# Order of the attention stage: last keys, first product, first own tile

## The chip, the cores and the metric

The kernel runs on the 8 cores of one Trainium2 chip. Each core computes 256 of the 2048 output rows; the cores exchange nothing. The metric is the device time of the slowest core in microseconds. Five engines work side by side on a core, each through its own queue in order: TensorE (PE, products and transposes), VectorE (DVE), ScalarE (ACT), GpSimd (POOL) and SyncE (SP). They meet at semaphores only.

## What is computed

A block of two expert layers with an attention between them, all in fp32 accuracy:

```python
x = x + 0.5 * _L0_ffn_ref(_layernorm(x), w1, b1, w2, b2, wr, br)
x = x + _L0_attn_ref(_layernorm(x), W)
x = x + 0.5 * _L0_ffn_ref(_layernorm(x), w1, b1, w2, b2, wr, br)

# attention, x is (2, 1024, 128)
scores = einsum('btd,bsd->bts', x, x) * scale
probs = softmax(scores)
vacuum_mask = probs < 0.01
vac_sum = where(vacuum_mask, probs, 0).sum(-1)
sparse = where(vacuum_mask, 0, probs); sparse /= sparse.sum(-1) + 1e-9
out = einsum('bts,bsd->btd', sparse, x) + 0.01 * einsum('btd,od->bto', broadcast(vac_sum), W)

# expert layer: 4 experts of width 512, top 2 by a router, exact gelu
```

## The kernel before

Each core holds all 1024 tokens of its batch as 8 tiles of 128 rows; its own two tiles are tiles 0 and 1. The first expert layer is computed for all 8 tiles, the attention and the second expert layer for the two own tiles alone (`OT` = 2). The change lies between the two layers.

**Keys in three parts.** `PARTS` splits the keys into tiles 0 to 3 (part 0), tiles 4 and 5 (part 1, "keys 4 and 5") and tiles 6 and 7 (part 2, `END`, "last keys"), in the order in which the first layer finishes them. For each part, DVE or ACT normalises the rows (`aN`, L913, L746), PE transposes them (`normed_T`, L556), ACT copies the transpose to SBUF (`aT_copy`, L673) and PE multiplies it with the query tile q (`scores(c, q)`, L566). ACT takes the exponential of each block with its row sum (`exp`, L755). `SCORE_ORDER` is PE's order of the six blocks, `EXP_ORDER` is ACT's.

**Threshold and kept scores.** For each query tile DVE adds the row sums (`early_sum`, L1118; `threshold`, L1124) and keeps the exponentials above the threshold piece by piece (`keep`, L1131; `PIECES`: three pieces for tile 0, of 2, 2 and 4 key tiles, two pieces of 4 for tile 1). PE transposes each piece (`kept_T`, L573), ACT copies it (`keptT_copy`, L673), PE multiplies it with the normalised rows (`attend`, L583) into one bank per query tile. DVE's small sums (`full_sum`, `kept_sums`, L1138 to L1154) give the factors, `attention_vacuum` (L1159) and `attention_out` (L1166) add the two results to the row tile X.

**Into the second layer.** `own_norm_start` takes the statistics of the finished own tile, POOL the inverse root (L861), DVE normalises (L913), PE transposes (`x_T`, L497, parts `OWN_PART` and `OWN_PART + 1`), ACT copies the transpose (`x_hi`: `own_xT`, then the rounded `own_hi`), DVE forms the low part (`x_lo`, L929). PE does the first three units of the expert layer ahead, one own tile at a time, straight from `own_xT` (`own_ups`, L424; ACT's `early_gelu`, L709), then the router products (`own_logits`, L517) and the rest (`up`, L404 to L410; `rows_down`, L445).

The order on each engine is written out by hand. The places that matter: PE's list from `scores` to `own_ups(1)`; ACT's list, where `keptT_copy(0, 0)` stands ahead of the last exponential; DVE's list from `threshold(0)` to `router_rank(OWN_G)`. `attend(q, 0)` waits for all six exponentials, since the second tile's product goes to the bank in which the last scores were.

Of the kernel before, what the change touches and what calls it, by code (L numbers as in the profile page):

```python
# [11 lines left out]
P = 128  # L12
# [8 lines left out]
OT = 2  # L21
# [13 lines left out]
def build(nc, data, out):  # L35
# [4 lines left out]
    N = NT * P  # L40
# [82 lines left out]
    with ExitStack() as ctx:  # L123
# [141 lines left out]
        def xT_ps_of(part):  # L265

            bank = (prep_ps[:], y_ps[:, 2, :], prep_ps[:], y_ps[:, 1, :], y_ps[:, 1, :])[part]
            return bank[:, 0:X_PARTS[part][1] * P]
# [14 lines left out]
        def part_of(part, transposed):  # L283

            first, n = X_PARTS[part]
            return transposed[:, first * P:(first + n) * P]
# [27 lines left out]
            bank = (y_ps[:, 0, :], prep_ps[:])[q] if c == END else h_ps[:, OT * q + c, :]  # L314
            return bank[:, 0:PARTS[c][1] * P]

        SCORE_ORDER = [(c, q) for c in range(NPART) for q in range(OT)]
        EXP_ORDER = [(0, 0), (0, 1), (1, 0), (END, 0), (1, 1), (END, 1)]

        def scored(c, q):  # L320
# [7 lines left out]
        def piece_count(q, i):  # L328

            return len(PIECES[0]) * q + i + 1  # L330
# [52 lines left out]
        def _(pe):  # L383
# [105 lines left out]
            def x_T(part):  # L489

                first, n = X_PARTS[part]
                if part == OWN_PART - 1:
                    pe.wait_ge(router, 2)
                tiles_before = first if part < OWN_PART else NT + first
                for t in range(n):
                    pe.wait_ge(ffn_norm.y_done, tiles_before + t + 1)
                    last = transpose(xT_ps_of(part)[:, t * P:(t + 1) * P], ffn_normed[:, first + t, :], ident[:])  # L497
                last.then_inc(xT_ps, 1)
# [60 lines left out]
            def scores(c, q):  # L559

                pe.wait_ge(aT_done, c + 1)
                if c < END:
                    pe.wait_ge(h_gelu, FFN1_UNITS - NBUF + OT * q + c + 1)
                    if OT * q + c == END_BANK:
                        pe.wait_ge(gated, OWN_SHARE)
                mm(scores_at(c, q), aT[:, q * P:(q + 1) * P], aT[:, keys(c)], start=True, stop=True).then_inc(score_ps, 1)  # L566
# [6 lines left out]
                    last = transpose(piece_ps(q, i)[:, at - first:at - first + P], kept[:, q, at:at + P], ident[:])  # L573
                last.then_inc(keptT_ps, 1)

            def attend(q, i):
                pe.wait_ge(keptT_done, piece_count(q, i))
                first, end = PIECES[q][i]
                if i == 0:
                    pe.wait_ge(w_sum_done, 1)  # L580
                    pe.wait_ge(exp_done, OT * NPART)
                for at in range(first, end, P):
                    last = mm(att_ps(q), keptT[:, q, at:at + P], aN[:, at // P, :], start=(at == 0), stop=(at + P == N))  # L583
                if end == N:
                    last.then_inc(att_ps_done, 1)
# [47 lines left out]
                scores(c, q)  # L633
            normed_T(1)
            W_row_sums()
            for q in range(OT):
                scores(1, q)
            normed_T(END)
            for q in range(OT):
                scores(END, q)  # L640
            kept_T(0, 0)
            kept_T(0, 1)
            attend(0, 0)
# [3 lines left out]
            attend(0, 2)  # L647
            kept_T(1, 1)
            attend(1, 0)
            attend(1, 1)  # L650

            x_T(OWN_PART)
            own_ups(0)
            x_T(OWN_PART + 1)
            rows_bank_free(OWN_SHARE)
# [15 lines left out]
        def _(act):  # L671
            def copy(dst, src):
                return nc.scalar.activation(dst, src, ACT.Copy)  # L673
# [25 lines left out]
            def early_gelu(u, t):  # L699

                _, _, ks, _, n, _ = UNITS[u]
                b = u % NBUF
                if t < OT - 1:
                    act.wait_ge(own_up, u - FFN1_UNITS + 1)
                else:
                    act.wait_ge(h_up, u + 1)
                for i, k in enumerate(ks):
                    cols = slice(i * n + t * P, i * n + (t + 1) * P)
                    last = nc.scalar.activation(h_full[:, b, cols], h_ps[:, b, cols], ACT.Gelu, bias=b1_col[:, k:k + 1])  # L709
                last.then_inc(own_gelu if t < OT - 1 else h_gelu, 1)  # L710

            def x_hi(part):
                act.wait_ge(xT_ps, part + 1)
                if part < OWN_PART:
                    copy(part_of(part, xT_hi), xT_ps_of(part)).then_inc(xT_hi_done, 1)
                else:
                    t = part - OWN_PART
                    copy(part_of(part, own_xT), xT_ps_of(part)).then_inc(own_xT_done, 1)
                    act.wait_ge(own_xT_done, t + 1)
                    copy(part_of(part, own_hi), part_of(part, own_xT)).then_inc(xT_hi_done, 1)  # L720

            def tanh(g):
                act.wait_ge(router, router_ops(g + 1) - 1)
# [34 lines left out]
            def keptT_copy(q, i):  # L758
                act.wait_ge(keptT_ps, piece_count(q, i))
                first, end = PIECES[q][i]  # L760
                copy(keptT[:, q, first:end], piece_ps(q, i)).then_inc(keptT_done, 1)
# [48 lines left out]
            exp(1, 0)  # L810
            exp(END, 0)
            exp(1, 1)
            keptT_copy(0, 0)
            exp(END, 1)
            for i in range(1, len(PIECES[0])):
                keptT_copy(0, i)
            for i in range(len(PIECES[1])):
                keptT_copy(1, i)
            load_gelu_table()
            x_hi(OWN_PART)  # L820
            for u in range(OWN_AHEAD):
                early_gelu(FFN1_UNITS + u, 0)
            x_hi(OWN_PART + 1)
            for u in range(OWN_AHEAD, OWN_EARLY):
                early_gelu(FFN1_UNITS + u, 0)
            for u in range(OWN_EARLY):
                early_gelu(FFN1_UNITS + u, 1)
                if u == OWN_TANH:
                    tanh(OWN_G)
# [67 lines left out]
        def _(dve):  # L897
# [12 lines left out]
            def normalise(norm, dst, part, first, n):  # L910
                dve.wait_ge(norm.rstd_done, part)
                for t in range(first, first + n):
                    ve.tensor_scalar(dst[:, t, :], X[:, t, :], norm.mean_var[:, t, 0:1], norm.rstd[:, t:t + 1],  # L913
                                     ALU.subtract, ALU.mult).then_inc(norm.y_done, 1)

            def shift_of_norm():

# [244 lines left out]
            def attention_out(q):  # L1162
                dve.wait_ge(att_vac, q + 1)
                dve.wait_ge(att_small[q], 7)
                dve.wait_ge(att_ps_done, q + 1)
                ve.scalar_tensor_tensor(out=X[:, q, :], in0=att_ps(q), scalar=inv_den[:, q:q + 1], in1=X[:, q, :],  # L1166
                                        op0=ALU.mult, op1=ALU.add).then_inc(att_out, 1)
# [114 lines left out]
            kept_sums(0)  # L1282
            attention_vacuum(0)
            keep(1, 1)
            attention_out(0)
            own_norm_start(0)
            full_sum(1)
            kept_sums(1)
            attention_vacuum(1)
            normalise(ffn_norm, ffn_normed, OWN_PART + 1, 0, 1)  # L1290
            attention_out(1)
            own_norm_start(1)
            x_lo(OWN_PART)
            normalise(ffn_norm, ffn_normed, OWN_PART + 2, 1, 1)
            router_rank(OWN_G)
            x_lo(OWN_PART + 1)
            router_choice(OWN_G)
# [53 lines left out]
```

## Time and profile before

| | us |
|---|---|
| median of 3 runs | 94.37 (94.36 to 94.37) |
| the profiled execution | 94.38 |
| its span, slowest core (core 3) | 92.6 |
| spans of the other cores | 90.3 to 92.0 |

| core 3 | busy us | share of span | instructions |
|---|---|---|---|
| PE | 85.8 | 93% | 489 |
| DVE | 64.7 | 70% | 222 |
| ACT | 57.8 | 62% | 126 |
| POOL | 20.5 | 22% | 33 |

A row of a timeline or chain begins with its start in us from the start of the span and its duration; "128x256 f32 x2" is the shape and the number of instructions. In brackets stands how long the engine was idle before it, and who released it. The granted clock (PEclk) is 1.00 at 2.4 GHz and 0.50 at 1.2 GHz, and lies between where a window holds some of both.

### The profile page before, as it was taken

Reading aid. Unit: us, or ns where it says so; the run is one execution under the profiler, and the core shown is the slowest. Engines: PE = TensorE matmul, PEld = TensorE weight load, DVE = VectorE, ACT = ScalarE, POOL = GpSimd, SP = SyncE. Lnnn points to the kernel's source line nnn. Section 1 sums busy time; section 2 is a strip of 40 time slices with the busy share of each in tenths; the row PEclk is TensorE's granted clock in tenths of the full one; section 3 lists DMA queues with packets and bytes.
Section 4 is the critical chain, followed back from the end, with each engine's and each line's share of the span. In section 5 each row is a group of like instructions: output and inputs, shape, how many; then the busy total and the mean of one; then the engine's idle time right before and its main releaser. Section 6 shows DMA issues by size and latency. Waiting matters only on the chain.

```text
span 92.6 us, 1487 instructions; the slowest of 8 cores (90.3 to 92.6 us)
## 1 busy us (share of the span) xinstructions
PE 85.8 (93%) x489; PEld 72.5 (78%) x489; DVE 64.7 (70%) x222; ACT 57.8 (62%) x126; POOL 20.5 (22%) x33
## 2 busy tenths in 40 slices
PE   3999999999999999999999999996579979999990
PEld 3777998857688888888888989954369959999980
DVE  2564559779979995989989789962486482785241
ACT  0713998548787777769686657466442588786400
POOL 5140450910000484825230013070000021000000
PEclk9999999999999999999999999999975999999999
DMA  2979920008500017600000000000000000000001
GB/s 50 192 227 305 296 97 0 0 18 234 219 0 4 0 28 234 198 0 0 0 0 7 0 0 0 0 0 0 0 4 7 0 0 0 0 0 7 0 0 57
DMA packets 2719, 5.05 MB, mean 55 GB/s; under 512 B 536, under 2 KB 1432, under 8 KB 2456
## 3 DMA queue, kind: packets, MB, share of 16 engines
q1 hardware_dynamic: 2136, 4.56, 17.7%
q10 hardware_dynamic: 576, 0.41, 1.6%
q8 instruction: 4, 0.07, 0.4%
q14 instruction: 3, 0.02, 0.1%
HBM read 4.80 MB, written 0.16 MB: 54 GB/s over the span
## 4 chain that ended last, share of the span: by engine, by line
PE 89%; DVE 4%; ACT 3%; issue 1%; DVEq 0%
PE y_ps L445 11%; PE h_ps L410 10%; PE h_ps L404 10%; PE h_ps L407 9%; PE h_ps L590 6%; PE y_ps L484 6%; PE y_ps L481 6%; PE y_ps L486 6%; PE y_ps L485 6%; PE h_ps L424 3%; PE h_ps L566 3%; PE y_ps L583 3%; PE h_ps L573 2%; PE prep_ps L510 1%; PE h_ps L445 1%
## 5 line engine op out<-in xcount | busy, mean ns | idle before, releaser
L1024 DVE TENSOR_TENSOR h_lo<-h_ps,h_hi 128x512 fp32r<-128x512 f32 x22 | 15.1, 686 | 3.2 <-ACT h_ps L696 2.9
L692 ACT ACTIVATE h_hi<-h_ps,w_in_sb 128x512 fp32r<-128x512 f32 x17 | 11.7, 690 | 7.1 <-PE h_ps L410 7.0
L404 PE MATMUL h_ps<-xT_hi,w_hi 128*128 128x512 f32 (+1 forms) x40 | 15.6, 391 | 0.0
L696 ACT ACTIVATE h_full<-h_ps,w_in_sb 128x256 f32<-128x256 f32 (+1 forms) x28 | 12.3, 496 | 4.7 <-PE h_ps L410 4.7
L696 ACT ACTIVATE h_ps<-h_ps,w_in_sb 128x512 f32<-128x512 f32 x22 | 14.5, 657 | 0.8 <-PE h_ps L410 0.8
L410 PE MATMUL h_ps<-xT_lo,w_hi 128*128 128x512 f32 (+1 forms) x40 | 14.2, 356 | 0.0
L407 PE MATMUL h_ps<-xT_hi,w_lo 128*128 128x512 f32 (+1 forms) x40 | 13.9, 348 | 0.0
L445 PE MATMUL y_ps<-w_raw,h_full 128*128 128x128 f32 x88 | 11.2, 275 | 0.0
L445 PEld LDWEIGHTS y_ps<-w_raw,h_full 128*128 128x128 f32 x88 | 10.5, 191 | 0.0
L484 PE MATMUL y_ps<-h_hi,w_lo 128*128 128x512 f32 x22 | 9.1, 414 | 0.2 <-issue 0.2
L404 PEld LDWEIGHTS h_ps<-xT_hi,w_hi 128*128 128x128 f32 x40 | 7.5, 188 | 1.9 <-issue 0.5
L410 PEld LDWEIGHTS h_ps<-xT_lo,w_hi 128*128 128x128 f32 x40 | 7.5, 187 | 1.8 <-DVE xT_lo L929 0.7
L407 PEld LDWEIGHTS h_ps<-xT_hi,w_lo 128*128 128x128 f32 x40 | 7.5, 188 | 1.6 <-issue 0.5
L485 PE MATMUL y_ps<-h_lo,w_hi 128*128 128x512 f32 x22 | 8.7, 396 | 0.0
L486 PE MATMUL y_ps<-h_hi,w_hi 128*128 128x512 f32 x22 | 8.7, 396 | 0.0
L843 POOL TENSOR_TENSOR w_lo<-w_in_sb,w_hi 128x512 fp32r<-128x512 f32 x3 | 3.9, 1288 | 17.9 <-DVE y_sum L1038 12.6
L590 PE MATMUL h_ps<-warm 128*128 128x512 f32 x13 | 5.9, 625 | 1.5 <-DVE warm L1175 1.5
L861 POOL TENSOR_TENSOR ffn_rstd<-ffn_mean_var,neg_half 128x2 f32<-128x2 f32 (+2 forms) x5 | 3.6, 716 | 16.5 <-DVE ffn_mean_var L907 16.5
L1086 DVE SCALAR_TENSOR_TENSOR X<-y_ps,row_gates,X 128x128 f32<-128x128 f32 x11 | 3.4, 343 | 4.2 <-PE y_ps L445 3.9
L481 PE MATMUL y_ps<-h_full,w_raw 128*128 128x256 f32 (+1 forms) x20 | 6.1, 421 | 0.0
L848 POOL TENSOR_TENSOR w_lo<-w_raw,w_hi 128x512 fp32r<-128x512 f32 x4 | 5.1, 1284 | 3.6 <-DVE ffn_normed L913 3.2
L590 PEld LDWEIGHTS h_ps<-warm 128*128 128x128 f32 x13 | 4.0, 326 | 2.3 <-DVE warm L1175 1.5
(156 smaller groups left out, 167.2 us busy)
## 6 DMA issues: line engine op xcount, KB each, us to landing
gate_all<-gate_dram SPq DMA_DIRECT2D x2, 1024.0 KB, 5.9
w_raw<-data SPq DMA_DIRECT2D x4, 256.0 KB, 8.6
w_in_sb<-data SPq DMA_DIRECT2D x3, 256.0 KB, 8.8
X<-data SPq DMA_DIRECT2D x2, 128.0 KB, 2.9
X<-data SPq DMA_DIRECT2D x1, 256.0 KB, 8.3
w_in_sb<-data ACTq DMA_DIRECT2D x1, 136.0 KB, 4.4
w_in_sb<-data ACTq DMA_DIRECT2D x1, 128.0 KB, 2.8
const_in<-data ACTq DMA_DIRECT2D x1, 70.0 KB, 6.4
```

What stands on the lines that cost most here:

```text
L404: mm(ps, hi, hi_x, start=True, stop=False)
L407: mm(ps, lo, hi_x, start=False, stop=False)
L410: last = mm(ps, hi, lo_x, start=False, stop=True)
L445: last = mm(rows_ps(share, t), h_full[:, u % NBUF, i * n + t * P:i * n + (t + 1) * P], w2_raw[:, k, :], start=(k % HT == 0 and (t == 0 or ...
L481: last = mm(ps, w2_raw[:, k, :], h_full[:, b, cols], start=start, stop=stop)
L484: mm(ps, w2_lo[:, k, :], hi, start=start, stop=False)
L485: mm(ps, w2_hi[:, k, :], lo, start=False, stop=False)
L486: last = mm(ps, w2_hi[:, k, :], hi, start=False, stop=stop)
L590: mm(h_ps[:, NBUF - 1, :], warm[:, 0:P], warm[:], start=True, stop=True)
L692: nc.scalar.activation(h_hi[:, b, cols], h_ps[:, b, cols], ACT.Gelu, bias=b1_col[:, k:k + 1])
L696: last = nc.scalar.activation(full[:, b, cols], h_ps[:, b, cols], ACT.Gelu, bias=b1_col[:, k:k + 1])
L1024: ve.tensor_tensor(h_lo[:, b, :], h_ps[:, b, :], h_hi[:, b, :], ALU.subtract).then_inc(h_lo_done, 1)
```

## The change

PE transposes the last keys ahead of the scores of keys 4 and 5, and then takes the four remaining blocks tile by tile. The first product of tile 0 waits for the bank of the W row sums only; the wait for all exponentials stays with tile 1. In tile 1's second piece, the transpose of the first own tile is put ahead of the last of the four products. ACT does all six exponentials ahead of the copies of kept scores. The copy of the first own tile's transpose goes from ACT to DVE (`first_own_copy`); ACT's copy of the second stands between the second and third early unit, and both rounding copies (`own_round`) behind them. On DVE `full_sum(1)` goes ahead of `attention_out(0)`, `attention_vacuum(1)` behind the new copy, and the first `x_lo` behind the second tile's normalisation. No products are added only to keep PE busy.

```diff
--- before.py
+++ after.py
@@ -314,7 +314,7 @@
             bank = (y_ps[:, 0, :], prep_ps[:])[q] if c == END else h_ps[:, OT * q + c, :]
             return bank[:, 0:PARTS[c][1] * P]
 
-        SCORE_ORDER = [(c, q) for c in range(NPART) for q in range(OT)]
+        SCORE_ORDER = [(0, q) for q in range(OT)] + [(c, q) for q in range(OT) for c in range(1, NPART)]
         EXP_ORDER = [(0, 0), (0, 1), (1, 0), (END, 0), (1, 1), (END, 1)]
 
         def scored(c, q):
@@ -573,12 +573,12 @@
                     last = transpose(piece_ps(q, i)[:, at - first:at - first + P], kept[:, q, at:at + P], ident[:])
                 last.then_inc(keptT_ps, 1)
 
-            def attend(q, i):
-                pe.wait_ge(keptT_done, piece_count(q, i))
-                first, end = PIECES[q][i]
+            def attend(q, i, *part):
+                first, end = part or PIECES[q][i]
+                if first == PIECES[q][i][0]:
+                    pe.wait_ge(keptT_done, piece_count(q, i))
                 if i == 0:
-                    pe.wait_ge(w_sum_done, 1)
-                    pe.wait_ge(exp_done, OT * NPART)
+                    pe.wait_ge(*((w_sum_done, 1) if q == 0 else (exp_done, OT * NPART)))
                 for at in range(first, end, P):
                     last = mm(att_ps(q), keptT[:, q, at:at + P], aN[:, at // P, :], start=(at == 0), stop=(at + P == N))
                 if end == N:
@@ -633,11 +633,9 @@
                 scores(c, q)
             normed_T(1)
             W_row_sums()
-            for q in range(OT):
-                scores(1, q)
             normed_T(END)
-            for q in range(OT):
-                scores(END, q)
+            for c, q in SCORE_ORDER[OT:]:
+                scores(c, q)
             kept_T(0, 0)
             kept_T(0, 1)
             attend(0, 0)
@@ -647,9 +645,10 @@
             attend(0, 2)
             kept_T(1, 1)
             attend(1, 0)
-            attend(1, 1)
-
+            attend(1, 1, N // 2, N - P)
             x_T(OWN_PART)
+            attend(1, 1, N - P, N)
+
             own_ups(0)
             x_T(OWN_PART + 1)
             rows_bank_free(OWN_SHARE)
@@ -711,13 +710,16 @@
 
             def x_hi(part):
                 act.wait_ge(xT_ps, part + 1)
-                if part < OWN_PART:
-                    copy(part_of(part, xT_hi), xT_ps_of(part)).then_inc(xT_hi_done, 1)
-                else:
-                    t = part - OWN_PART
-                    copy(part_of(part, own_xT), xT_ps_of(part)).then_inc(own_xT_done, 1)
-                    act.wait_ge(own_xT_done, t + 1)
-                    copy(part_of(part, own_hi), part_of(part, own_xT)).then_inc(xT_hi_done, 1)
+                copy(part_of(part, xT_hi), xT_ps_of(part)).then_inc(xT_hi_done, 1)
+
+            def own_copy(t):
+                act.wait_ge(xT_ps, OWN_PART + t + 1)
+                copy(part_of(OWN_PART + t, own_xT), xT_ps_of(OWN_PART + t)).then_inc(own_xT_done, 1)
+
+            def own_round(t):
+                act.wait_ge(own_xT_done, t + 1)
+                part = OWN_PART + t
+                copy(part_of(part, own_hi), part_of(part, own_xT)).then_inc(xT_hi_done, 1)
 
             def tanh(g):
                 act.wait_ge(router, router_ops(g + 1) - 1)
@@ -810,19 +812,18 @@
             exp(1, 0)
             exp(END, 0)
             exp(1, 1)
-            keptT_copy(0, 0)
             exp(END, 1)
-            for i in range(1, len(PIECES[0])):
-                keptT_copy(0, i)
-            for i in range(len(PIECES[1])):
-                keptT_copy(1, i)
+            for q in range(OT):
+                for i in range(len(PIECES[q])):
+                    keptT_copy(q, i)
             load_gelu_table()
-            x_hi(OWN_PART)
             for u in range(OWN_AHEAD):
                 early_gelu(FFN1_UNITS + u, 0)
-            x_hi(OWN_PART + 1)
+            own_copy(1)
             for u in range(OWN_AHEAD, OWN_EARLY):
                 early_gelu(FFN1_UNITS + u, 0)
+            for t in range(OT):
+                own_round(t)
             for u in range(OWN_EARLY):
                 early_gelu(FFN1_UNITS + u, 1)
                 if u == OWN_TANH:
@@ -912,6 +913,11 @@
                 for t in range(first, first + n):
                     ve.tensor_scalar(dst[:, t, :], X[:, t, :], norm.mean_var[:, t, 0:1], norm.rstd[:, t:t + 1],
                                      ALU.subtract, ALU.mult).then_inc(norm.y_done, 1)
+
+            def first_own_copy():
+
+                dve.wait_ge(xT_ps, OWN_PART + 1)
+                ve.tensor_copy(part_of(OWN_PART, own_xT), xT_ps_of(OWN_PART)).then_inc(own_xT_done, 1)
 
             def shift_of_norm():
 
@@ -1282,16 +1288,17 @@
             kept_sums(0)
             attention_vacuum(0)
             keep(1, 1)
+            full_sum(1)
             attention_out(0)
             own_norm_start(0)
-            full_sum(1)
             kept_sums(1)
+            normalise(ffn_norm, ffn_normed, OWN_PART + 1, 0, 1)
+            first_own_copy()
             attention_vacuum(1)
-            normalise(ffn_norm, ffn_normed, OWN_PART + 1, 0, 1)
             attention_out(1)
             own_norm_start(1)
+            normalise(ffn_norm, ffn_normed, OWN_PART + 2, 1, 1)
             x_lo(OWN_PART)
-            normalise(ffn_norm, ffn_normed, OWN_PART + 2, 1, 1)
             router_rank(OWN_G)
             x_lo(OWN_PART + 1)
             router_choice(OWN_G)
```

## Rows read from the trace of the kernel before

**Rows 1.** The list of cores: span and mean granted clock, cores 0 and 3.
```profile
core 0: 90.8 us, clock 1.000
...
core 3: 92.6 us, clock 0.980
```

**Rows 2.** Windows of core 3: length; PE, PEld, DVE, ACT, POOL busy; PEclk; DMA.
```profile
64.00:68.00 4.00, 2.28 (x11) 1.14 (x9) 2.01 (x9) 2.22 (x10) 0.00 (x0) 1.00 0.00 0
68.00:72.00 4.00, 3.74 (x19) 3.77 (x20) 2.71 (x13) 1.09 (x5) 0.00 (x0) 0.57 0.03 6
...
76.00:80.00 4.00, 4.00 (x35) 3.99 (x36) 1.68 (x9) 2.83 (x11) 0.54 (x1) 1.00 0.00 0
80.00:88.00 8.00, 8.00 (x72) 8.00 (x72) 4.55 (x20) 5.42 (x16) 0.00 (x0) 1.00 0.01 2
```

**Rows 3.** Chain of waits of core 3, attention's products (start, us, what).
```profile
68.26 1.04 PE y_ps L583 x4
...
72.94 0.36 DVE X L1166
```

**Rows 4.** Chain of waits of core 0, the same steps.
```profile
68.05 0.68 PE y_ps L583 x4
...
71.15 0.36 DVE X L1166
```

**Rows 5.** Timeline of core 0, scores of the last keys (start us, us, engine, line).
```profile
62.34 0.35 DVE L913 TENSOR_SCALAR aN<-X,att_mean_var,att_rstd 128x128 f32<-128x128 f32 x1 [0.45 <-POOL att_rstd L861]
...
62.59 0.59 ACT L755 ACTIVATE expS<-h_ps 128x512 f32<-128x512 f32 x1
...
64.13 0.38 ACT L673 ACTIVATE aT<-y_ps 128x256 f32<-128x256 f32 x1 [0.86 <-PE y_ps L556]
...
65.30 0.38 ACT L755 ACTIVATE expS<-y_ps 128x256 f32<-128x256 f32 x1 [0.42 <-PE y_ps L566]
...
65.88 0.21 DVE L1124 TENSOR_SCALAR Z_thresh<-Z_part,Z_early 128x1 f32<-128x1 f32 x1 [0.81 <-ACT expS L755]
```

**Rows 6.** Timeline of core 0, kept scores and the exponential behind the first copy.
```profile
67.02 0.74 DVE L1131 SCALAR_TENSOR_TENSOR kept<-expS,Z_thresh 128x512 f32<-128x512 f32 x1
...
67.15 0.38 ACT L673 ACTIVATE keptT<-h_ps 128x256 f32<-128x256 f32 x1 [1.01 <-PE h_ps L573]
...
67.44 0.38 ACT L755 ACTIVATE expS<-prep_ps 128x256 f32<-128x256 f32 x1
...
67.69 0.08 DVE L1131 DVE_READ_ACCUMULATOR kept<-expS,Z_thresh 128x1 f32 x1
...
68.01 0.21 DVE L1124 TENSOR_SCALAR Z_thresh<-Z_part,Z_early 128x1 f32<-128x1 f32 x1 [0.24 <-ACT expS L755]
...
68.48 0.75 DVE L1131 SCALAR_TENSOR_TENSOR kept<-expS,Z_thresh 128x512 f32<-128x512 f32 x1
...
70.07 0.74 DVE L1131 SCALAR_TENSOR_TENSOR kept<-expS,Z_thresh 128x512 f32<-128x512 f32 x1
```

**Rows 7.** Timeline of core 0, a PSUM read by DVE, then the own tiles.
```profile
62.59 0.28 DVE L1113 TENSOR_SCALAR w_sum_all<-y_ps 128x128 f32<-128x128 f32 x1
...
73.11 0.34 DVE L913 TENSOR_SCALAR ffn_normed<-X,ffn_mean_var,ffn_rstd 128x128 f32<-128x128 f32 x1
...
73.50 0.33 PE L497 MATMUL y_ps<-ident,ffn_normed 128*128 128x128 f32 x1
...
73.51 0.35 DVE L1166 SCALAR_TENSOR_TENSOR X<-prep_ps,inv_den,X 128x128 f32<-128x128 f32 x1
...
73.87 0.28 ACT L673 ACTIVATE own_xT<-y_ps 128x128 f32<-128x128 f32 x1 [0.19 <-PE y_ps L497]
...
74.20 1.60 PE L424 MATMUL h_ps<-own_xT,w_in_sb 128*128 128x128 f32 x12 [0.37 <-ACT own_xT L673]
...
75.08 0.35 DVE L913 TENSOR_SCALAR ffn_normed<-X,ffn_mean_var,ffn_rstd 128x128 f32<-128x128 f32 x1 [0.25 <-POOL ffn_rstd L861]
...
75.64 0.27 PE L497 MATMUL y_ps<-ident,ffn_normed 128*128 128x128 f32 x1
```

## The prediction, made before the changed kernel was run

> **What bounds the kernel now.** First the list of cores: the time is that of the slowest core, core 3 with 92.6 us, at a mean clock of 0.980, while core 0 needs 90.8 us at 1.000 [rows 1]. So about 1.8 us of the time is not work but a difference between cores that run the same program. The windows of core 3 say where it lies: from 64 to 68 TensorE (PE) is busy 2.28 of 4 us at the full level (2.4 GHz); from 68 to 72 it is busy 3.74 of 4 us, but the granted clock is 0.57, that is, mostly the lower level (1.2 GHz) [rows 2]. PE stood still a good part of the time before the fall, and the fall landed on the densest part of attention.
>
> Then the chain of waits, on both cores. From the first product of attention to the row that adds the first query tile's result, core 3 needs 72.94 - 68.26 = 4.68 us, core 0 71.15 - 68.05 = 3.10 us [rows 3, 4]. The half clock therefore costs 1.58 us; the other 0.2 us core 3 had lost before (68.26 against 68.05). I work out the change on core 0, whose durations are those of the full clock, and then carry it over to core 3.
>
> Last the timeline of core 0 from 62 to 76 us. It shows a serial stretch in which no engine is full: scores, exponentials (ScalarE, ACT), threshold and kept scores (VectorE, DVE), transposes, copies, products, normalisation of the first own tile, first expert products at L424. From 76 us on PE runs without a gap until its last product (4.00 of 4 us, 8.00 of 8 us) [rows 2], so what reaches PE sooner there ends sooner. All the edits lie in the serial stretch.
>
> **The change, part by part.**
>
> **Last keys transposed before the scores of keys 4 and 5.** Now the copy of the last keys' transpose starts at 64.13, because PE does the scores of keys 4 and 5 first. Its input was there long before: DVE starts the last normalised tile at 62.34, and by the later pair 73.11 to 73.50 a transpose follows 0.39 us behind such a start: 62.73, ready for ACT 0.37 us later (73.50 to 73.87), at 63.10 [rows 5, 7]. ACT is then inside the exponential of 62.59; the next ACT work can start about 0.58 us after it (estimate: its 0.59 us less the overlap), 63.17. The copy moves from 64.13 to 63.17, 0.96 us sooner. The exponential of the last keys, 1.17 us behind (64.13 to 65.30), goes to 64.34, and the threshold, 0.58 us behind that (65.30 to 65.88), to 64.92 [rows 5]. The scores of keys 4 and 5 of the first tile run in PE while ACT copies, so they cost nothing; without that cover it would be one product of the half 1.17 us. The moved transposes issue no DMA.
>
> **First product not behind all exponentials.** Now the last exponential (67.44) stands in ACT's queue behind the first copy of kept scores (67.15), and the first product (68.05) waits for it; so does the second tile's threshold (68.01) [rows 4, 6]. In the new order all six exponentials lie ahead of the copies. The first copy comes 1.27 us after the threshold now (65.88 to 67.15), so it goes to 66.19; a copy of that size holds PE for 0.44 us (0.38 us and the hand-over): the first product starts at 66.63, not 68.05, 1.42 us sooner. DVE: the third piece comes 1.14 us after the threshold (65.88 to 67.02) and holds it 0.67 us (67.02 to 67.69); the second threshold is then at 66.73, the next piece at 67.20 (0.47 behind, 68.01 to 68.48), the last at 68.79 (1.59 behind, 68.48 to 70.07) [rows 6]. The product's own 3.10 us to the adding row then give 69.73. DVE has to finish the last piece (68.79 + 0.67) and the two small steps of the second tile's full sum moved ahead, some 0.34 us (estimate: what is left of the 0.47 us at 68.01 after the threshold), so 69.80. The adding row goes from 71.15 to 69.80: 1.35 us. DVE, not PE, is late next here, by less than 0.1 us.
>
> **First own tile copied by DVE, small sums moved.** From the adding row to normalisation with nothing between takes 75.08 - 73.51 = 1.57 us; for the first tile it takes 1.96 us now (71.15 to 73.11), since the second tile's sums and its vacuum row stand between [rows 4, 7]. With the vacuum row moved behind, normalisation is at 71.37. Transpose and copy follow after 0.39 and 0.37 us: copy at 72.13. PE must be free at 71.76; by my count it has just issued the third of the last four products then, which is why the fourth is moved behind the transpose (0.24 us, in the shadow of the copy). DVE's copy is not in the trace: the nearest row, DVE reading 128x128 from the same memory, is 0.28 us, ACT's copy is 0.28 us too [rows 7]. I take 0.28 us and ACT's hand-over (73.87 to 74.20), bounds 0.25 to 0.45: the first expert products go from 74.20 to about 72.5, 1.7 us sooner. The Trainium skill ("Perfetto Trace Analysis", section "Optimizing Scalar/DVE Operations") speaks against moving this copy: it gives VectorE about 125 ns of access on PSUM and ScalarE about 51 ns; by it the sum would be 0.07 us poorer. The two rows of 0.28 us do not show that difference.
>
> **What this adds.** DVE waits at its copy from 71.7 to 72.1, and the second tile's vacuum row and adding row stand behind it. Copy 0.28 us, vacuum row about 0.3 us (a row of that size, 75.08, takes 0.35 and overlaps): the second adding row is at 72.7, normalisation 1.57 us later at 74.27, not 75.08, and the transpose 0.39 us later at 74.66, not 75.64. PE's expert products end 1.44 us after 72.5 (74.20 to 75.64), at 73.94. So PE now waits 0.7 us for the second tile where today it waits for nothing, and of the 1.7 us only 75.64 - 74.66 = 0.98 us is left. The rounding copies that ACT now does later, and the shift of the router behind the first low part, are about 0.2 us later relative to PE; they end before PE asks for them, because six products lie between. If that cover is gone they cost up to 0.2 us.
>
> **The clock.** Nothing in the change touches it directly, and its cost is the one unknown that no row of this order shows. Bounds: 1.58 us saved (no core falls), or nothing (a core falls as now). By the times above PE is busy about 3.4 of the 4 us from 64 to 68 (estimate: scores until 65.2, the transposes of two pieces some 0.8 us, products from 66.6 on) instead of 2.28 [rows 2]. The gaps that are left, 0.7 us each at most, lie between stretches of work. I take the full 1.58 us, since the fall stood right behind a stretch in which PE was idle for 1.7 of 4 us, and that stretch fills up.
>
> **Sum.** 92.6 - 1.58 - 0.98 = 90.0 us of span on core 3; 0.98 alone puts core 0 at 89.8. The profiled execution took 94.38 us, 1.8 more than its span, and the median is 94.37, so the same 1.8 is added: 91.8 us. The bounds above (copy, router, hand-overs, core 3's 0.2 us of earlier delay) give 91.3 to 92.3.
>
> **Rivals.**
> A. The half clock stays on at least one core, elsewhere in the same attention stretch or on the new 0.7 us wait. For it: core 0 has the same gaps today and does not fall, so the order does not settle it alone. Against it: the fuller stretch. Only the 0.98 us is gained: 93.4 us (93.0 to 93.7).
> B. The clock holds, but the second tile's chain is longer than counted, because DVE is held at its copy behind a later transpose (PE's third product or the threshold steps being 0.3 to 0.6 us late). For it: transpose and products meet within 0.1 us in my count. Result 92.2 to 92.8 us.
> C. Slower: the wait for the second tile makes the clock fall a second time, onto the expert products from 74.7 us on, while the first fall stays. A second half-clock stretch in dense work costs about what the first does, 1.6 us, against 0.98 gained: 95.0 us. It decides from the point where both fall on the same core; one alone gives A. Against it: after 74.7 PE is as full as today.
> D. The change does nothing: the first product still waits, for the copies instead of the exponentials, and the clock falls as now: 94.4 us. Against it: the 0.96 us at ACT's copy is work order alone.
>
> **How the numbers follow.** Forecast 70%, A 14%, B 10%, C 3%, D 3%. The range 91.2 to 93.0 holds forecast and B. Faster by over 0.2% (about what a measurement of this kernel can tell from no change): forecast, A and B less a hundredth for each of the other two, 0.92; same (D) 0.04, slower (C) 0.04.
>
> **What would show it.** Clock: every core's mean clock about 1.0 and slowest and fastest core within 0.8 us. Scores: last keys' copy directly behind the second exponential, first product about 1.4 us sooner on a core of full clock. Own tile: expert products at L424 1.7 us sooner, then a PE gap of about 0.7 us ahead of the second own transpose, released by DVE's normalisation. If that gap is missing the gain is larger; if a core still shows 0.98, A holds. The forecast fails most easily on the clock.

## The result, and the profile after

The changed kernel takes 92.03 us (median of 6 runs, 91.91 to 92.58) against 94.41 us before (94.36 to 94.47). The ratio is 0.976, 95% interval 0.973 to 0.979: faster by 2.4 per cent. The forecast was 91.8 us, range 91.2 to 93.0. Medians and ranges here and below take in every run; the ratios leave out runs that count as slow (over 1.5 per cent above the kernel's fastest, or one half of the chip over 1 per cent longer than the other at a lower clock).

The list of cores of the changed kernel (span, mean granted clock):

```profile
core 0: 89.9 us, clock 1.000
core 1: 90.8 us, clock 1.000
...
core 3: 90.0 us, clock 1.000
```

No core lost any clock, in this or in the five other runs; core 3, which showed 0.980 before [rows 1], is at 1.000. The slowest core is now core 1, for another reason, told below. In the windows of core 0 (columns as in [rows 2]) the stretch from 64 to 68 us is the one that the change fills:

```profile
64.00:68.00 4.00, 3.38 (x21) 2.45 (x20) 3.09 (x15) 2.32 (x11) 0.00 (x0) 1.00 0.02 6
68.00:72.00 4.00, 4.00 (x35) 3.75 (x35) 3.33 (x19) 2.81 (x4) 0.55 (x1) 1.00 0.00 0
72.00:76.00 4.00, 3.23 (x27) 2.85 (x26) 1.74 (x6) 2.41 (x11) 0.54 (x1) 1.00 0.00 0
76.00:80.00 4.00, 4.00 (x36) 4.00 (x36) 3.17 (x18) 3.12 (x12) 0.00 (x0) 1.00 0.00 0
```

PE is busy 3.38 of 4 us from 64 to 68, against 2.28 in [rows 2] on core 3 and 2.07 on core 0; in return a larger hole has come up from 72 to 76 (3.23, before 3.51). The two windows of core 0 in the kernel before:

```profile
64.00:68.00 4.00, 2.07 (x9) 1.08 (x8) 2.01 (x9) 2.44 (x11) 0.00 (x0) 1.00 0.00 0
...
72.00:76.00 4.00, 3.51 (x28) 3.11 (x28) 2.84 (x15) 3.29 (x10) 1.08 (x2) 1.00 0.00 0
```

Where the hole is and who makes it stands in the timeline of core 0 of the changed kernel (start us, us, engine, line; in brackets the idle time before it and its releaser). Its first scores begin at 60.20 us, 0.09 us later than in the kernel before (60.11), so that much is to be taken off each start:

```profile
63.24 0.39 ACT L672 ACTIVATE aT<-y_ps 128x256 f32<-128x256 f32 x1
...
65.00 0.21 DVE L1130 TENSOR_SCALAR Z_thresh<-Z_part,Z_early 128x1 f32<-128x1 f32 x1 [0.70 <-ACT expS L757]
...
66.27 0.79 ACT L672 ACTIVATE keptT<-h_ps 128x256 f32<-128x256 f32 x2 [0.52 <-PE h_ps L573]
...
66.71 0.71 PE L583 MATMUL y_ps<-aN,keptT 128*128 128x128 f32 x4
...
69.84 0.35 DVE L1172 SCALAR_TENSOR_TENSOR X<-y_ps,inv_den,X 128x128 f32<-128x128 f32 x1
...
71.41 0.35 DVE L914 TENSOR_SCALAR ffn_normed<-X,ffn_mean_var,ffn_rstd 128x128 f32<-128x128 f32 x1 [0.17 <-POOL ffn_rstd L862]
...
71.81 0.33 PE L497 MATMUL y_ps<-ident,ffn_normed 128*128 128x128 f32 x1
...
72.18 0.29 DVE L920 COPY own_xT<-y_ps 128x128 f32<-128x128 f32 x1 [0.42 <-PE y_ps L497]
...
72.53 1.60 PE L424 MATMUL h_ps<-own_xT,w_in_sb 128*128 128x128 f32 x12 [0.16 <-DVE own_xT L920]
72.77 0.35 DVE L1172 SCALAR_TENSOR_TENSOR X<-prep_ps,inv_den,X 128x128 f32<-128x128 f32 x1
...
74.34 0.35 DVE L914 TENSOR_SCALAR ffn_normed<-X,ffn_mean_var,ffn_rstd 128x128 f32<-128x128 f32 x1 [0.66 <-POOL ffn_rstd L862]
...
74.74 0.33 PE L497 MATMUL y_ps<-ident,ffn_normed 128*128 128x128 f32 x1 [0.61 <-DVE ffn_normed L914]
```

These answer to [rows 4 to 7]. The copy of the last keys went from 64.13 to 63.24, the threshold from 65.88 to 65.00, the first product (L583) from 68.05 to 66.71, the row that adds the first tile's result (L1172) from 71.15 to 69.84, the first own products (L424) from 74.20 to 72.53. Then the second tile: the last row shows PE waiting 0.61 us for DVE's normalisation, in front of a transpose that before had no wait [rows 7]. Of 1.67 us gained at the first own products 75.64 - 74.74 = 0.90 us are left, 0.99 us with the later start taken off.

The start of the kernel moves from core to core and from execution to execution. To compare kernels without it, I use below the length from the first scores (the first row of L566) to the end of the span, on core 0: 90.8 - 60.11 = 30.7 us before, 89.9 - 60.20 = 29.7 us after. Among the cores of one execution whose clock holds it differs by 0.2 us at most.

### The profile page after: what moved, and what is told of

The parts are those of the page before. It is cut to its first block, busy times and chain, and to the rows that moved or that the text cites. A ratio compares the mean times of both kernels' runs of the same rounds, so it can differ in the third digit from the quotient of the medians.

```text
span 90.8 us, 1487 instructions; the slowest of 8 cores (89.8 to 90.8 us)
## 1 busy us (share of the span) xinstructions
PE 84.5 (93%) x489; PEld 70.5 (78%) x489; DVE 64.7 (71%) x223; ACT 57.6 (63%) x125; POOL 20.5 (23%) x33
## 4 chain that ended last, share of the span: by engine, by line
PE 76%; DVE 7%; DMA 6%; issue 4%; ACT 2%; POOLq 1%; POOL 1%; SPq 0%; DVEq 0%
PE y_ps L445 11%; PE h_ps L410 10%; PE h_ps L404 10%; PE h_ps L407 9%; PE y_ps L484 6%; PE y_ps L481 6%; PE y_ps L486 6%; PE y_ps L485 6%; DMA X<-data 6%; DVE kept L1137 3%; PE h_ps L566 2%; PE h_ps L424 2%; ACT expS L757 1%; PE prep_ps L497 1%; PE prep_ps L510 1%
## 5 line engine op out<-in xcount | busy, mean ns | idle before, releaser
L590 PE MATMUL h_ps<-warm 128*128 128x512 f32 x13 | 5.8, 616 | 1.5 <-DVE warm L1181 1.5
L862 POOL TENSOR_TENSOR att_rstd<-att_mean_var,neg_half 128x1 f32<-128x1 f32 (+2 forms) x4 | 2.8, 706 | 12.7 <-DVE att_mean_var L908 12.7
```

Source lines behind the costliest of these rows:

```text
L862: gp.tensor_tensor(norm.rstd[:, t], norm.mean_var[:, t, 1], neg_half[:, t], ALU.pow).then_inc(norm.rstd_done, 1)
```

## The experiments

Two questions were open. Theory 1 against theory 2: does the clock hold because PE is filled ahead of attention, or is the fall an accident that the order doesn't touch? (One count weighs against the second: in each of the 39 runs of the kernel before that were made beside the experiments one to six cores fell, to a mean clock of 0.982 or less; in the 11 runs of the changed kernel none did.) And theory A against its rival: does the own-tile part of the change earn something, or does the wait that it adds cost more?

**Scores alone.** The kernel before with two edits:

```diff
-        SCORE_ORDER = [(c, q) for c in range(NPART) for q in range(OT)]
+        SCORE_ORDER = [(0, q) for q in range(OT)] + [(c, q) for q in range(OT) for c in range(1, NPART)]
...
-            for q in range(OT):
-                scores(1, q)
             normed_T(END)
-            for q in range(OT):
-                scores(END, q)
+            for c, q in SCORE_ORDER[OT:]:
+                scores(c, q)
```

> Only the last keys' transpose ahead of the scores of keys 4 and 5, and the tile-by-tile score order. Both theories: everything from the threshold to the own tile comes 0.96 us sooner than before (first product at 67.1 instead of 68.05 on core 0), since the last exponential stays behind the first copy. Theory 1 (the clock falls because PE stands still a good part of the time ahead of attention): PE is busy about 2.9 instead of 2.1 of 4 us from 64 to 68 us, no core falls, 94.4 - 0.96 - 1.58 = 91.9 us. Theory 2 (the fall is an accident of the execution that the order does not touch): at least one core still falls, 93.4 us.

Measured: 92.08 us (91.98 to 92.83), ratio 0.975 (0.971 to 0.979), all cores at clock 1.0, 29.7 us from the first scores to the end. One window and two rows of core 0:

```profile
64.00:68.00 4.00, 2.92 (x19) 2.06 (x18) 3.04 (x14) 1.95 (x9) 0.00 (x0) 1.00 0.01 2
```

```profile
66.21 0.38 ACT L753 ACTIVATE expS<-prep_ps 128x256 f32<-128x256 f32 x1
...
66.82 0.68 PE L583 MATMUL y_ps<-aN,keptT 128*128 128x128 f32 x4 [0.53 <-ACT expS L753]
```

PE is busy 2.92 of 4 us, and the clock holds, in all six runs. The first product still waits 0.53 us for the last exponential, but it begins 6.96 us behind the first scores (59.86) instead of 7.94. This one edit alone gives all that the whole change gives: theory 1 as expected, and a first sign that the other parts together bring nothing more.

**First product alone.** The kernel before with

```diff
                 if i == 0:
-                    pe.wait_ge(w_sum_done, 1)
-                    pe.wait_ge(exp_done, OT * NPART)
+                    pe.wait_ge(*((w_sum_done, 1) if q == 0 else (exp_done, OT * NPART)))
...
-            keptT_copy(0, 0)
             exp(END, 1)
-            for i in range(1, len(PIECES[0])):
-                keptT_copy(0, i)
-            for i in range(len(PIECES[1])):
-                keptT_copy(1, i)
+            for q in range(OT):
+                for i in range(len(PIECES[q])):
+                    keptT_copy(q, i)
```

> Only the first product freed from the last exponential, and all exponentials ahead of the copies. The first product goes from 68.05 to about 67.6 (first copy stays at 67.15, plus 0.44), the row that adds the first tile's result from 71.15 to 70.7: 0.46 us sooner. PE busy from 64 to 68 rises only from 2.1 to about 2.4 us. Theory 1: the stretch stays half empty, some cores may still fall, 93.9 us if one does, 92.4 us if none does. Theory 2: 93.9 us.

Measured: 93.37 us (92.42 to 94.77), ratio 0.984 (0.979 to 0.989). In four of the six runs one core fell, to 0.981, in two none did. The list of cores of the profiled one, and the windows of core 4:

```profile
core 0: 90.5 us, clock 1.000
...
core 4: 91.8 us, clock 0.981
```

```profile
64.00:68.00 4.00, 2.54 (x11) 1.46 (x10) 2.21 (x11) 2.58 (x11) 0.00 (x0) 0.91 0.01 2
68.00:72.00 4.00, 4.00 (x26) 4.00 (x26) 2.34 (x12) 1.33 (x3) 0.00 (x0) 0.67 0.02 4
```

One core of eight fell in the profiled execution; the span of the others is 89.9 to 90.7 us. From the first scores to the end it is 30.2 us on core 0, 0.4 us less than before, as worked out (0.46). The stretch stays half empty and the fall stays possible: between theory 1's two numbers. The spread is not the clock's alone: in the slowest run, 94.77, the slowest core had the full clock.

**Both orders, own tile as before.** The two edits above together.

> Score order and freed first product together, own tile as in the kernel before. Theory A (the own-tile part costs time, because the second tile waits behind VectorE's copy): the first own tile's products start about 0.3 us later than in the changed kernel (72.85 on core 0), but the second own transpose follows them without a gap at 74.3 instead of 74.74; 91.6 us, 0.4 us less than the changed kernel. Rival (the own-tile part earns the 0.35 us by which the first own tile comes sooner): 92.4 us. Clock at full level on all cores by theory 1.

Measured: 91.69 us (91.49 to 91.98), ratio 0.969 (0.965 to 0.973); 29.3 us from the first scores (60.43) to the end, 0.4 us less than the whole change. Timeline of core 0:

```profile
72.44 0.35 DVE L1161 SCALAR_TENSOR_TENSOR X<-prep_ps,inv_den,X 128x128 f32<-128x128 f32 x1
...
72.78 0.28 ACT L670 ACTIVATE own_xT<-y_ps 128x128 f32<-128x128 f32 x1 [0.17 <-PE y_ps L497]
...
73.11 1.60 PE L424 MATMUL h_ps<-own_xT,w_in_sb 128*128 128x128 f32 x12 [0.37 <-ACT own_xT L670]
...
74.16 0.35 DVE L908 TENSOR_SCALAR ffn_normed<-X,ffn_mean_var,ffn_rstd 128x128 f32<-128x128 f32 x1 [0.43 <-POOL ffn_rstd L856]
...
74.56 0.33 PE L497 MATMUL y_ps<-ident,ffn_normed 128*128 128x128 f32 x1
```

The first own products begin 12.68 us behind the first scores, 0.35 us later than in the changed kernel (72.53 - 60.20 = 12.33). The second transpose follows them without a wait, 14.13 us behind, where the changed kernel has 14.54; the second tile's adding row (L1161) stands 12.01 us behind, there 12.57. Theory A: the later first tile ends sooner.

**Own tile alone.** The changed kernel with the two edits above undone.

> Only the own-tile part: VectorE's copy, transpose ahead of the last product, small sums and low parts moved; scores and first product as before. Theory A: first own products 0.35 us sooner (73.85 on core 0), second own transpose 0.35 us later (76.0 instead of 75.64), 94.75 us, slower than before by 0.4 per cent. Rival: 94.05 us. The clock falls as before on some core, since the stretch ahead of attention is not touched.

Measured: 94.91 us (94.80 to 95.43), ratio 1.0046 (1.0019 to 1.0072): slower, by about the 0.4 us expected; 31.1 us from the first scores (60.14) to the end on core 0. Its row of the second transpose, and the windows of core 5, whose mean clock is 0.964:

```profile
76.07 0.33 PE L497 MATMUL y_ps<-ident,ffn_normed 128*128 128x128 f32 x1 [0.60 <-DVE ffn_normed L919]
```

```profile
64.00:68.00 4.00, 2.26 (x9) 1.39 (x10) 2.31 (x12) 2.41 (x11) 0.00 (x0) 0.88 0.00 0
68.00:72.00 4.00, 4.00 (x20) 4.00 (x20) 2.67 (x13) 1.09 (x2) 0.00 (x0) 0.50 0.03 6
72.00:76.00 4.00, 3.98 (x27) 3.79 (x26) 1.85 (x10) 2.01 (x4) 0.55 (x1) 0.76 0.00 0
```

The first own products begin at 73.86, 13.72 us behind the first scores and 0.37 sooner than before (14.09), but the wait of 0.60 us is there too, and the second transpose comes 15.93 us behind, 0.40 later than before (15.53): both as theory A has it. Four of eight cores fell; on core 5 the lower level went on from about 67 to 74 us, 33.7 us from the first scores (59.78) to the end. That is not rival C, which lets the second tile's wait bring a second fall: the clock was back before that wait, which comes at about 78 us on this core, and one of the 39 runs of the kernel before has a core at 0.964 too.

**The kernel before, filled.** This decides between the theories on the clock without moving any work:

```diff
+            fill(4)
             kept_T(0, 0)
             kept_T(0, 1)
+            fill(3)
             attend(0, 0)
...
+            def fill(count):
+                for _ in range(count):
+                    mm(y_ps[:, 1, :], warm[:, 0:P], warm[:], start=True, stop=True)
```

> The kernel before, order untouched, with seven products of zeros whose result nobody reads: four between the last scores and the first transpose of kept scores, three between those transposes and the first product, where PE stands still today. Each takes about 0.2 us at the full clock. Theory 1 (PE's standing still lets the clock fall): all cores at clock 1.0, 94.4 - 1.6 = 92.8 us, with the work of every core in the same places as on core 0 before (first product near 68.05 plus at most 0.1). Theory 2 (the fall does not depend on how full PE is): at least one core still near 0.98, 94.4 us or, if the fillers get in the way, up to 94.8.

Measured: 93.07 us (92.82 to 94.22), ratio 0.985 (0.984 to 0.987), every core at clock 1.000, spans 90.4 to 91.3 us. Core 0, window, and the fillers (L590, y_ps) with the first product:

```profile
64.00:68.00 4.00, 3.78 (x18) 2.68 (x19) 2.37 (x12) 2.33 (x11) 0.00 (x0) 1.00 0.00 0
```

```profile
64.94 1.28 PE L590 MATMUL y_ps<-warm 128*128 128x512 f32 x4
...
66.88 0.94 PE L590 MATMUL y_ps<-warm 128*128 128x512 f32 x3
...
67.66 0.67 PE L583 MATMUL y_ps<-aN,keptT 128*128 128x128 f32 x4
```

The first product is 7.95 us behind the first scores (59.71), as before (7.94): the fillers delay nothing and bring no work forward. All that changes is the clock, and 1.3 us go (94.39 in the runs beside it). In the other four runs no core was below 0.998 either; in the slowest, 94.22, the slowest core had the full clock. Theory 2 falls.

**The second tile's wait: vacuum row (`attention_vacuum`) ahead of the copy.**

```diff
-            first_own_copy()
             attention_vacuum(1)
+            first_own_copy()
```

> The changed kernel with one line moved: VectorE does the second tile's vacuum row in the 0.42 us in which it waits for the first own transpose, ahead of its copy and not behind it. Theory A (PE's 0.61 us of waiting ahead of the second own transpose comes from what stands behind VectorE's copy): the second adding row comes 0.3 us sooner, the wait shrinks to about 0.3 us, 91.7 us. Rival (the wait comes from the last product, which was moved behind the transpose): nothing moves, 92.0 us.

Measured: 92.38 us (91.65 to 102.1), where 91.7 was expected; ratio 0.976 (0.973 to 0.979), from four runs of 91.65 to 92.46. That is no gain in time over the changed kernel, and inconclusive as a time: in the profiled execution one core began its first scores 1.8 us behind core 0 (61.92 on core 7). On core 0 the adding row comes at 72.47 and

```profile
72.47 0.35 DVE L1172 SCALAR_TENSOR_TENSOR X<-prep_ps,inv_den,X 128x128 f32<-128x128 f32 x1
...
74.44 0.33 PE L497 MATMUL y_ps<-ident,ffn_normed 128*128 128x128 f32 x1 [0.35 <-DVE ffn_normed L914]
```

the wait shrinks from 0.61 to 0.35 us, 29.5 us from the first scores (60.16) to the end instead of 29.7. Nearly half of the wait came from the vacuum row behind DVE's copy, as theory A has it; the adding row is 0.26 us sooner (12.31 us behind the first scores, not 12.57).

**Copy on ScalarE.** With the copy gone from VectorE, the vacuum row stands in its wait here too:

```diff
-            first_own_copy()
             attention_vacuum(1)
...
             load_gelu_table()
+            own_copy(0)
```

> The changed kernel with the first own copy back on ScalarE, behind its table load, and the vacuum row where VectorE waited. ScalarE is free only at about 72.4 instead of 72.18 us on core 0, so the first own products start 0.2 us later (72.75), but VectorE goes straight on with the second tile: second own transpose at about 74.3 instead of 74.74. Theory A: 91.6 us, 0.4 us less than the changed kernel, though its first own tile is later. Rival (the sooner first own tile is what counts): 92.2 us.

Measured: 91.61 us (91.58 to 92.23), ratio 0.9725 (0.970 to 0.975); the first own products 12.40 us behind the first scores, 0.07 us later than in the changed kernel, not 0.2; 29.5 us to the end. The median is the expected one, the trace is not: the second transpose stands 14.28 us behind the first scores, where the forecast of 74.3 means 14.1. On core 0 (first scores at 60.97):

```profile
73.28 0.35 DVE L1173 SCALAR_TENSOR_TENSOR X<-prep_ps,inv_den,X 128x128 f32<-128x128 f32 x1 [0.48 <-PE prep_ps L583]
...
75.25 0.33 PE L497 MATMUL y_ps<-ident,ffn_normed 128*128 128x128 f32 x1 [0.28 <-ACT h_full L708]
```

PE's wait is down to 0.28 us (the row names ACT; on five other cores it is DVE's normalisation, 0.27 us). But the adding row, 12.31 us behind the first scores, the second transpose and the 29.5 us to the end are the same as with the copy on VectorE and the vacuum row ahead: the copy's place earned nothing more. The adding row now waits 0.48 us for the last product, which the change had moved behind the transpose, and with that product ahead of the transpose it stands at 12.01 (both orders). So the rival of the run before named a real wait too. No run puts this product back by itself; that it makes up the rest of the own-tile part's cost is read from the rows.

**Vacuum row ahead, and one unit's down products in the wait.** The vacuum row as above, and on PE the first down products (`rows_down`) ahead of the second transpose:

```diff
             own_ups(0)
-            x_T(OWN_PART + 1)
             rows_bank_free(OWN_SHARE)
             for u in OWN_FIRST:
                 pe.wait_ge(own_gelu, u - FFN1_UNITS + 1)
                 rows_down(u, range(OT - 1))
+                if u == OWN_FIRST[0]:
+                    x_T(OWN_PART + 1)
```

> The vacuum row ahead of the copy as in the run before last, and PE takes the first unit's down products of the first own tile (0.45 us, its gelu is done by then) ahead of the second own transpose, in the wait. Theory A: the wait is filled or gone, the second round of own products starts about 0.65 us sooner relative to the first tile's adding row (5.7 us behind it, 6.33 in the changed kernel), 91.35 us, below both kernels and below the run with both orders alone. Rival (the second transpose and its copy then come later and the router products wait for them): 91.7 us, no gain over the vacuum row alone.

Measured: 92.12 us (91.94 to 93.04), ratio 0.978 (0.974 to 0.981), where 91.35 was expected: a miss. But from the first scores to the end it was 29.2 us on core 0, and the slowest two cores had their first scores at 60.9. So it was run once more beside the changed kernel, the two orders alone and a variant with the copy on ScalarE.

> The changed kernel, unaltered, on the same chip as the next three, to compare them with. From the first scores to the end 29.7 us on every core, as in its first profile; 91.9 to 92.1 us, the spread coming from the start of the kernel (the first scores begin between 60.1 and 61.1 us there).

> Both orders without the own-tile part, again beside the changed kernel. Theory A (the own-tile part costs): 29.3 us from the first scores to the end on every core, 0.4 us less than the changed kernel, 91.6 us. Rival (the earlier difference of the medians lay in the start of the kernel): 92.0 us.

> The copy on ScalarE and the vacuum row in VectorE's wait, and besides one unit's down products ahead of the second own transpose, in the 0.4 us that PE still waits there. Theory A: from the first scores to the second round of own products 15.35 us (15.71 without the down products, 15.97 in the changed kernel), to the end 29.05 us, 91.35 us: below both kernels. Rival: the router products wait for the second copy instead, 29.4 us, 91.6 us.

> The copy on VectorE with the vacuum row ahead of it and the down products in PE's wait, again beside the changed kernel. If its 92.1 us came from the start of the kernel (first scores at 59.4 to 60.9 us there), it is now 0.5 us below the changed kernel, 91.5 us, with 29.2 us from the first scores to the end; if there is a cost in it that the profile of one execution does not show, 92.1 us again.

| | median us (range) | ratio to before (95%) | first scores to end, core 0 |
|---|---|---|---|
| changed kernel again | 91.97 (91.92 to 92.18) | 0.975 (0.973 to 0.978) | 29.7 |
| both orders again | 91.82 (91.54 to 92.35) | 0.973 (0.970 to 0.977) | 29.3 |
| copy on ScalarE, down products | 91.54 (91.40 to 92.04) | 0.971 (0.968 to 0.974) | 29.3 |
| vacuum row, down products | 91.42 (91.31 to 91.63) | 0.969 (0.967 to 0.972) | 29.2 |

The last one beats both kernels: its slowest run, 91.63, is under the fastest of the changed kernel. The kernel is the same as in the 92.12 above, and so is its length from the first scores on; in the profiled executions the slowest core's first scores began at 60.9 there and at 60.3 here, which is the difference (92.02 against 91.40). For the other runs of the two sets, made on two chips, that is not shown. PE's list on core 0 of the last:

```profile
71.96 1.60 PE L424 MATMUL h_ps<-own_xT,w_in_sb 128*128 128x128 f32 x12 [0.16 <-DVE own_xT L921]
73.48 0.68 PE L445 MATMUL y_ps<-w_raw,h_full 128*128 128x128 f32 x4
74.00 0.27 PE L497 MATMUL y_ps<-ident,ffn_normed 128*128 128x128 f32 x1
74.11 0.61 PE L445 MATMUL y_ps<-w_raw,h_full 128*128 128x128 f32 x4
74.64 0.61 PE L517 MATMUL prep_ps<-const_in,own_xT 128*128 128x4 f32 x4
```

The first down products stand where PE waited; behind the first row no wait is shown any more. The variant on ScalarE stayed 0.25 us short of its forecast from the first scores to the end (29.3, not 29.05): with the down products ahead, its second transpose (74.04) came behind them and not behind its input (ready about 73.86), and the router products then waited for the copy. That was its rival; the run with VectorE's copy has the same, by 0.1 us. Both orders against the changed kernel: 0.4 us less from the first scores on, in both executions, but only 0.15 us in the median of this second comparison, with overlapping ranges.

## Why the prediction was right, and where not

- **Where the time goes.** Right: the difference between the cores was the half clock. On core 3 of the kernel before the fall cost what the prediction said: 92.6 - 60.3 = 32.3 us from the first scores to the end, against 30.7 on core 0, 1.6 us (31.9 on core 2, which fell too). With the clock alone held (the kernel before, filled) the time falls by 1.3 us; the slowest core there is one whose first scores began at 60.6, 0.3 us later than core 3's, which is the difference.
- **That the clock holds.** Right, and shown by the filled kernel. The prediction put 14% on A, a fall that stays; the first-product edit alone shows such a fall (core 4, 0.981), with less of the stretch filled.
- **Scores and first product.** Each start worked out is met within 0.1 us, the 0.09 us of later start included: threshold 64.92 forecast, 65.00 measured; first product 66.63 and 66.71; adding row 69.80 and 69.84.
- **Own tile.** Normalisation 71.37 and 71.41, copy 72.13 and 72.18, products 72.5 and 72.53, second transpose 74.66 and 74.74; the new wait 0.7 and 0.61 us. DVE's copy takes 0.29 us (L920 above) against 0.28 us on ACT [rows 7], and the products follow 0.35 us behind its start, against 0.33 (73.87 to 74.20 before) and 0.31 in the run with the copy on ScalarE. By the figures of the Trainium skill ("Perfetto Trace Analysis", section "Optimizing Scalar/DVE Operations") the move to VectorE should cost 0.07 us, an estimate. The runs show a difference that way, but of 0.02 to 0.04 us.
- **The step that failed** is the credit given to the own-tile part. The prediction found the 1.7 us at the first tile and the 0.98 us that is left, and booked the difference as something not gained. Of the 1.7 us, 1.35 come from the two orders and about 0.35 from this part, and it did not ask what would be left without the part. The answer is more: the two orders alone leave 29.3 us from the first scores to the end, with the part 29.7. The sum was right since it followed the second tile to the end; the 0.35 us are a gain that nobody waited for.
- **The mis-sized term** is the start of the slowest core. The prediction carried core 3's 0.2 us over (span 90.0). In the profiled execution core 1 began its first scores at 61.05, 0.85 us behind core 0, and set the time with 90.8 us; with the other runs' slowest cores at 90.0 to 90.4 the median is 0.2 us above the forecast. So one sign did not come: the cores of the profiled execution lie 1.0 us apart, not within 0.8.
- **B and C.** Neither happened: the second transpose came at 74.74 where 74.66 was worked out, and the wait ahead of it brought no fall. The two cores with a mean of 0.964 (one in the own-tile part alone, one in a run of the kernel before) had the old order of the scores, and the traced one fell ahead of that wait and not behind it.

## What to carry to other kernels

Where cores of one program differ, read the granted clock of the slow core by stages first, and look at what its PE did ahead of the fall: filling that stretch with the kernel's own later work paid twice, once for the order and once for the clock. When two tiles run through the same chain, the end is set by the last one; an edit that brings the first tile forward can cost time if the second one's work then stands behind it on a shared engine, as the vacuum row behind VectorE's copy did (0.26 us). Test the parts of a change one by one even when the whole is a success: here the score order alone gave as much as the whole, since of the two others one gave 0.4 us more and the other took 0.4 us back.

## What was not expected of the hardware

Cores with the same order and the same waits differ: before, two of eight fell, in the own-tile kernel four of eight, and core 5 went from 67 to 74 us at the lower level. It is no property of a core: over the 39 runs of the kernel before each of the eight fell in some and held in others. What picks the cores was not tried.

The start of the kernel is less steady than all that follows. In the changed kernel's chain of waits on core 1 (start, us, what):

```profile
1.18 5.00 DMA X<-data
...
6.21 0.49 DVE ffn_stats L903 x2
...
7.09 0.62 PE prep_ps L497 x2
```

On core 0 of the same execution (timeline):

```profile
5.43 0.49 DVE L903 BATCH_NORM_STATS2 ffn_stats<-X 128x6 f32<-128x128 f32 x2 [0.87 <-DMA X<-data]
...
6.32 0.49 PE L497 MATMUL prep_ps<-ident,ffn_normed 128*128 128x128 f32 x2
```

These rows of X landed at 6.18 us on core 1, 5.00 us after their issue, and DVE's statistics and PE's first transpose waited for them; on core 0 the statistics began at 5.43 instead of 6.21 and the transpose at 6.32 instead of 7.09. From there to the first scores both cores run alike, so this is 0.8 of the 0.85 us. With the clock held, it decides in this execution which core is the slowest. It is not the only source: on core 5 of the run with the vacuum row and the down products, whose first scores were as late (60.91), that transpose began at 6.32 too. Nothing was tried on it.
